# Masked attention: products of queries and keys for four heads by chunks, with minima chunk by chunk

### What does this kernel compute?

```
qkv = x @ Wqkv + bqkv                 # x: (1354, 128), after a layernorm
q, k, v = jnp.split(qkv, 3, axis=-1)  # each split into 4 heads of 32
scores = jnp.einsum('hnd,hmd->hnm', qh, kh) * 32 ** -0.5
scores = scores + graph_bias * adj[None]
scores = jnp.where(adj[None] == 0, -1e9, scores)
attn = jax.nn.softmax(scores, axis=-1)
out = jnp.einsum('hnm,hmd->hnd', attn, vh)
return out.transpose(1, 0, 2).reshape(n, d) @ Wout + bout
```

### What does the change do?

The products are made chunk by chunk for all four heads of a tile: of a tile's 12 products, six are made in the first step and six in the second, each in the next of six banks, and each waits for the minimum that frees its bank. VectorE takes a minimum for each chunk, and after a tile's second step one reduction makes the minima of the four heads from the twelve. The exponentials of a tile wait for that reduction; ScalarE takes two of them ahead of the even pair's copies, one after the second copy and one after the fourth. TensorE turns a pair two steps after its products, instead of one. The masked scores have eight slots instead of four.

```
-    slots, turned_slots, blocks = 4, 8, 12
+    slots, turned_slots, blocks, score_banks = 4, 8, 12, 6
+    masked_slots, chunks = 8, len(CHUNKS)
...
+        def score_units(p):
+
+            for u in range(6 * p, 6 * p + 6):
+                t, c, hd = u // (heads * chunks), u // heads % chunks, u % heads
+                yield u, t, c, hd
...
                 def score(p):
-                    t, first = (2 * p) // heads, (2 * p) % heads
                     if p == 0:
                         pe.wait_ge(k_kept, 3)
                         pe.wait_ge(q_kept, 3)
-                    else:
-                        pe.wait_ge(maxed, 2 * p)
-                    for c, (a, wd) in enumerate(CHUNKS):
-                        for hd in (first, first + 1):
-                            mm = nc.tensor.matmul(core.ps[:, 3 * (hd % 2) + c, 0:wd],
-                                                  q[group(hd), t * P:(t + 1) * P], kf[group(hd), a:a + wd],
-                                                  start=True, stop=True)
-                    mm.then_inc(scored, 1)
+                    for u, t, c, hd in score_units(p):
+                        wait(pe, maxed, u - score_banks + 1)
+                        a, wd = CHUNKS[c]
+                        nc.tensor.matmul(core.ps[:, u % score_banks, 0:wd], q[group(hd), t * P:(t + 1) * P],
+                                         kf[group(hd), a:a + wd], start=True, stop=True).then_inc(scored, 1)
...
-                for p in range(pairs + 3):
+                for p in range(pairs + 4):
                     if p < pairs:
                         score(p)
-                    if p >= 1:
-                        for u in units.of(p - 1):
+                    if p >= 2:
+                        for u in units.of(p - 2):
                             turn(u)
...
-                for p in range(1, pairs + 3):
-                    if p <= pairs:
-                        for k in (2 * p - 2, 2 * p - 1):
-                            act.wait_ge(maxed, k + 1)
...
-                    for u in units.of(p - 1):
-                        if units.acts(u):
...
+                def exponential(k):
+                    act.wait_ge(topped, k // heads + 1)
+                    if k >= slots:
+                        prev = units.at[(k - slots) // 2, (k - slots) % 2, 2]
+                        act.wait_ge(turned, prev + 1)
+                    nc.scalar.activation(probs[:, k % slots, 0:N], masked[:, k % masked_slots, :], ACT.Exp,
+                                         bias=neg_max[:, k:k + 1], scale=-1.0,
+                                         accum_out=sums[:, k:k + 1]).then_inc(exp_made, 1)
+
+                for p in range(pairs + 2):
+                    if p < pairs and p % 2 == 0:
+                        exponential(2 * p)
+                        exponential(2 * p + 1)
+                    for i, u in enumerate([u for u in units.of(p) if units.acts(u)]):
...
+                        keep(act, act_copy(nc), u, kept_act)
+                        if p < pairs and p % 2 == 0 and i % 2 == 1:
+                            exponential(2 * p + 2 + i // 2)
...
-                def biggest(k):
...
+                def biggest(u, t, c, hd):
+                    k = heads * t + hd
+                    a, wd = CHUNKS[c]
+                    dve.wait_ge(scored, u + 1)
+                    if c == 0:
+                        dve.wait_ge(bias_made, t + 1)
+                        wait(dve, exp_made, k - masked_slots + 1)
+                    nc.vector.tensor_tensor_reduce(masked[:, k % masked_slots, a:a + wd], core.ps[:, u % score_banks, 0:wd],
+                                                   bias[:, t % 2, a:a + wd], 1.0, 3e38, ALU.add, ALU.min,
+                                                   smallest[:, t, hd, c:c + 1]).then_inc(maxed, 1)
+
+                def smallest_of_all(t):
+                    dve.wait_ge(maxed, heads * chunks * (t + 1))
+                    nc.vector.tensor_reduce(neg_max[:, heads * t:heads * (t + 1)], smallest[:, t], AX.X,
+                                            ALU.min).then_inc(topped, 1)
...
-                for p in range(pairs + 4):
+                for step in range(pairs + 5):
+                    p = step - 1
                     if p >= 2:
                         for u in units.of(p - 2):
...
-                    if p < pairs:
-                        biggest(2 * p)
-                        biggest(2 * p + 1)
+                    if step < pairs:
+                        for unit in score_units(step):
+                            biggest(*unit)
+                        if step % 2 == 1:
+                            smallest_of_all(step // 2)
```

More of the change, by code:

```diff
@@ L1319, in masked_attention @@
         links, edge, bias = sb("links", [P, 3, NP]), sb("edge", [P, NP]), sb("bias", [P, 2, NP])
-        masked, probs = sb("masked", [P, slots, N]), sb("probs", [P, slots, NP])
+        masked, probs = sb("masked", [P, masked_slots, N]), sb("probs", [P, slots, NP])
+        smallest = sb("smallest", [P, T, heads, chunks])
         turned_probs = sb("turned_probs", [P, turned_slots, blocks, P])
@@ L1325, in masked_attention @@
         (loaded, adj_in0, adj_in1, adj_in2, made, v_made, q_kept, k_kept, v_kept, small, edge_made, bias_made, scored,
-         maxed, exp_made, turned, kept_act, kept_dve, inv_made, inv_spread, mixed_made, cleared, x_added) = core.sems(
+         maxed, topped, exp_made, turned, kept_act, kept_dve, inv_made, inv_spread, mixed_made, cleared, x_added) = core.sems(
             *[f"{name}_{s}" for s in (
                 "loaded", "adj_in0", "adj_in1", "adj_in2", "made", "v_made", "q_kept", "k_kept", "v_kept", "small",
-                "edge_made", "bias_made", "scored", "maxed", "exp_made", "turned", "kept_act", "kept_dve", "inv_made", "inv_spread",
+                "edge_made", "bias_made", "scored", "maxed", "topped", "exp_made", "turned", "kept_act", "kept_dve", "inv_made", "inv_spread",
                 "mixed_made", "cleared", "x_added")])
@@ L1461, in _ @@
                 act.wait_ge(cleared, 1)
-                for p in range(1, pairs + 3):
-                    if p <= pairs:
-                        for k in (2 * p - 2, 2 * p - 1):
-                            act.wait_ge(maxed, k + 1)
[L1466 to L1471, removed]
-                    for u in units.of(p - 1):
-                        if units.acts(u):
[L1474 to L1477, removed]
+                def exponential(k):
[11 more added lines that the diff above has]
+                    for i, u in enumerate([u for u in units.of(p) if units.acts(u)]):
+                        if u[2] == 2 and u[0] >= 2:
+                            t = (u[0] - 2) // 2
+                            wait(act, mixed_made, t - 1) if u[0] % 2 == 0 else wait(act, x_added, t - 1)
+                        keep(act, act_copy(nc), u, kept_act)
+                        if p < pairs and p % 2 == 0 and i % 2 == 1:
+                            exponential(2 * p + 2 + i // 2)
             @block.vector
@@ L1493, in make_bias @@
                     dve.wait_ge(edge_made, t + 1)
-                    wait(dve, maxed, heads * (t - 1))
+                    wait(dve, maxed, heads * chunks * (t - 1))
                     nc.vector.scalar_tensor_tensor(out=bias[:, t % 2, :], in0=links[:, t % 3, :],
@@ L1555, in _ @@
                                                        accum_out=core.totals[:, t:t + 1]).then_inc(x_added, 1)
[L1556 to L1559, removed]
-                    if p < pairs:
-                        biggest(2 * p)
-                        biggest(2 * p + 1)
+                    if step % 2 == 0 and step // 2 + 1 < T:
+                        make_edge(step // 2 + 1)
+                    if step % 2 == 1 and (step + 1) // 2 < T:
+                        make_bias((step + 1) // 2)
+                    if step < pairs:
[3 more added lines that the diff above has]
+                            smallest_of_all(step // 2)
 class ScoreParts:
```

### What did one profiled run look like?

The page is one execution under the profiler, slowest core; times in us unless marked ns, Lnnn a source line. Parts: engine busy times, 40 slices in busy tenths (PEclk is TensorE's granted clock), DMA queues, the critical chain, the costliest instruction groups (busy, mean ns, idle before and its releaser), DMA issues. The chain is left out here.

```text
span 1149.6 us, 19407 instructions
## 1 busy us (share of the span) xinstructions
PE 924.9 (80%) x7245; PEld 698.1 (61%) x7249; DVE 830.3 (72%) x2089; ACT 598.4 (52%) x1054; POOL 66.8 (6%) x64
## 2 busy tenths in 40 slices
PE   6678878478869985776669889899989999977990
PEld 2238737477866754565535669667746666653990
DVE  6878388998985869999974869422467777746652
ACT  4513478821335346888845347453347666650560
POOL 0000001000000010000000000000000000001773
PEclk9999999889888997989978979899989999998995
DMA  1000005442005200000014300200040110014223
GB/s 31 1 1 1 1 10 197 136 150 79 1 1 210 105 12 1 2 1 2 1 36 180 107 4 1 75 1 1 1 140 31 48 52 27 1 48 140 52 52 100
DMA packets 31468, 58.52 MB, mean 51 GB/s; under 512 B 7167, under 2 KB 20974, under 8 KB 31374
## 3 DMA queue, kind: packets, MB, share of 16 engines
q1 hardware_dynamic: 28114, 52.78, 13.7%
q0 software_dynamic: 1856, 3.80, 1.4%
q10 hardware_dynamic: 1404, 0.69, 0.2%
HBM read 53.95 MB, written 3.31 MB: 50 GB/s over the span
## 5 line engine op out<-in xcount | busy, mean ns | idle before, releaser
L996 PE MATMUL psum<-ident,g_probs 128*128 128x128 f32 x605 | 85.8, 296 | 49.5 <-ACT g_probs L1087 43.0
L66 PE MATMUL psum<-x,ident 128*128 128x512 f32 x160 | 89.4, 720 | 41.0 <-PEq L60 29.8
L996 PEld LDWEIGHTS psum<-ident,g_probs 128*128 128x128 f32 x605 | 73.4, 152 | 58.6 <-ACT g_probs L1087 50.5
L1129 DVE CUSTOM_DVE_ANT_0 g_masked<-g_dst,link_mask 128x1354 f32<-128x1354 f32 x55 | 85.7, 1558 | 9.4 <-ACT g_dst L1054 9.4
L1135 DVE SCALAR_TENSOR_TENSOR g_masked<-g_dst,g_neg_src,g_masked 128x1354 f32<-128x1354 f32 x55 | 89.4, 1625 | 1.1
L66 PEld LDWEIGHTS psum<-x,ident 128*128 128x128 f32 x160 | 36.3, 235 | 85.8 <-issue 85.8
L515 DVE SCALAR_TENSOR_TENSOR x<-psum,comb,x 128x128 f32<-128x128 f32 x176 | 48.6, 344 | 53.3 <-PE psum L465 53.3
L1087 ACT ACTIVATE g_probs<-g_masked,g_neg_max 128x1354 f32<-128x1354 f32 x55 | 78.1, 1419 | 15.2 <-DVE g_masked L1135 12.9
L800 ACT ACTIVATE g_turned_probs<-psum 128x512 f32<-128x512 f32 (+2 forms) x90 | 48.4, 585 | 61.0 <-PE psum L1423 54.9
L1423 PE MATMUL psum<-ident,g_probs 128*128 128x128 f32 x484 | 70.9, 285 | 7.4 <-ACT g_turned_probs L800 6.5
L1504 DVE CUSTOM_DVE_ANT_0 g_masked<-psum,g_bias 128x1354 f32<-128x1354 f32 x44 | 67.1, 1563 | 10.8 <-PE psum L1383 10.8
(11 more groups left out here) (452 smaller groups left out, 1949.8 us busy)
## 6 DMA issues: line engine op xcount, KB each, us to landing
g_adj_t<-in_adj_t SPq DMA_DIRECT2D x22, 704.0 KB, 4.1
t_links<-in_adj SPq DMA_DIRECT2D x22, 704.0 KB, 6.7
g_links<-in_adj SPq DMA_DIRECT2D x11, 704.0 KB, 4.1
f_stock<-in_f_w SPq DMA_DIRECT2D x16, 256.0 KB, 5.0
f_w1s<-in_f_w SPq DMA_DIRECT2D x8, 128.0 KB, 2.5
f_w2s<-in_f_w SPq DMA_DIRECT2D x8, 128.0 KB, 2.7
f_n_rows<-n SPq DMA_DIRECT2D x1, 704.0 KB, 7.7
x<-in_x SPq DMA_DIRECT2D x1, 640.0 KB
```

The source lines that it names most:

```text
L66: self.nc.tensor.matmul(self.ps[:, bank, :], self.ident[:], self.x[:, 0:4, :].rearrange("p t c -> p (t c)"), start=True, stop=True)
L996: mm = nc.tensor.transpose(core.ps[:, 3 * (k % 2) + j // 4, (j % 4) * P:(j % 4 + 1) * P], probs[:, k % probs_slots, j * P:(j + 1) * P], co ...
L1129: nc.vector.tensor_tensor_reduce(masked[:, k % masked_slots, :], dst[:, hd, :], here, bend, -3e38, ALU.add, ALU.max, row_max[:, k:k + 1]). ...
```

### How long did it take before?

| | |
|---|---|
| time, median of 3 runs | 1149.31 us (1146.75 to 1151.5) |
| profiled execution, its own time | 1151.43 us |
| its span | 1149.6 us |
| TensorE busy (matmul) | 924.9 us, 80% |
| VectorE busy | 830.3 us, 72% |
| ScalarE busy | 598.4 us, 52% |
| mean granted TensorE clock | 0.919 of full speed |
| first and last minimum of this attention | start at 852.4 and 1010.8 us |
| exponentials of this attention (ScalarE) | 44, mean 1422 ns, 62.2 us in all |

### What was predicted before the run?

A chain through exponentials, copies, mixing products, bias and minima was to bound the kernel at 14.9 us per tile against 14.70; ten periods add 2 us, the stage's end a few more. Forecast 1152 us, range 1141 to 1162.

### Did it help?

Run time stayed within half a per cent, down by 0.44%.

The kernel became faster, by a little: the median is 1145.37 us (1139.04 to 1196.65) against 1150.26 us (1145.37 to 1151.71) in the same comparison. The ratio is 0.9956 with a 95% interval of 0.9942 to 0.9971, that is 3.3 to 6.7 us less; the 1196.65 us is a single disturbed run, which the ratio leaves out. The profiled execution has a span of 1138.3 us, 11.3 us less than the one of before, but most of that is not the change. The windows view shows it, here for the stretch from the start to this attention's first mask row (line L1489 before, L1497 after), first of before, then of after. The program ahead of that row is the same in both; the counts differ by a few because the row falls at a slightly different place in it.

The account below looks back on a forecast made before the run.

Parts of the forecast that it names:

- the bias: VectorE's making of the next tile's bias, in the chain ahead of the odd step's minima; priced at 1.68 us.
- the sum: The forecast's addition of the links through ScalarE, TensorE and VectorE for one tile: 14.9 us against 14.70 us.
- TensorE is the bound before the change: In the masked attention stage TensorE and its two turn banks set the pace, busy 13.64 of 14.70 us.
- The saving on TensorE: Query-key products in bursts of 4+2 and 2+4 take 1.7 and 1.4 us, saving about 1.9 us per tile.
- A chain replaces TensorE: In the changed stage a chain becomes the bound, as exponentials wait for the minima of all four heads; 14.9 us.
- odd minima: VectorE's minima in the odd step of a tile: 2 x 0.67 + 4 x 0.46 = 3.2 us.
- The chain is 14.9 us: Links from two exponentials through copies, mixing products, bias and minima to the reduction sum to 14.9 us per tile.
- the small product: A product VectorE makes in the chain after its two copies and before the bias; about 0.3 us.
- The hops: Put in one term with ScalarE's first copy, which frees the bank for the mixing products; together 0.8 us.
- The period before is 14.70 us: One tile of four heads before the change was taken as 14.70 us and set against the 14.9 us chain.
- The ends of the stage: The last tile's exponentials and turns add a few microseconds more than the earlier stop of the minima gives back.
- The other side: If copies and exponentials overlap better, TensorE's 12.8 us sets the pace, about 1132 us; chance of faster 0.22.

### Why was the prediction wrong?

The main cause of the outcome: four heads side by side took 1.39 us a tile off TensorE, which had set the period of 15.07 us (13.95 us of work and 1.1 us of waits for the copies that free the two banks in which it turns the probabilities). Only 0.67 us of it reached the period, because a chain through VectorE and ScalarE, new with this change, closes in 14.40 us. Over the ten intervals between the eleven tiles it is 8.1 us less: 6.7 us by the steady period, the rest mostly by shorter last intervals. The first exponential starts 12.7 us after the stage's first product instead of 5.9 us, and with it the first mixing products (turned probabilities by values) come 3.2 us later; so the stage gained 4.9 us and the kernel 0.44%. With two heads side by side and all the rest of the change kept, the period went back to exactly 15.07 us; with four heads and the bias moved out of the chain, it fell to 13.65 us.

The step that failed is the comparison of the new chain with the old period. The forecast set a chain of 14.9 us against a period of 14.70 us and so expected a small loss; the old period was 15.07 us and the chain closed in 14.40 us, so it was a gain. The measured time, 1145.4 us, lies in the stated range of 1141 to 1162 us all the same, but the range was wide and the sum pointed the other way. Step by step:

- *TensorE is the bound before the change.* Right. Moving VectorE's bias in the kernel before left the period at 15.07 us.
- *The saving on TensorE is about 1.9 us a tile.* Too large. The two bursts of products took 1.99 and 1.68 us, not 1.7 and 1.4, and busy time fell by 1.39 us. The three lengths lie on one line: bursts with 1354, 1024 and 842 columns one behind the other took 2.54, 1.99 and 1.68 us, that is 1.68 ns a column and 0.27 us fixed (an estimate; the profile models the ends of products). The forecast's 1.7 and 1.4 us are what the columns alone give, set against a measured 2.54 us that has the fixed part in it; 2.54 us scaled by columns would have given 1.9 and 1.6 us, a saving of 1.6 us. The Trainium skill, in "TensorEngine Tiling (Array Packing)", section "PSUM Bottleneck", says that tiling speeds up TensorE but not the emptying of PSUM. The trace agrees in kind: VectorE's busy time per tile did not fall but rose, from 11.8 to 12.4 us in the steady tiles.
- *A chain replaces TensorE: reduction, two exponentials, first copy, mixing products, VectorE's copies, bias, odd minima.* Right, link by link; it is the chain that the trace shows, and with the bias alone moved out of it the period fell by 0.75 us, so it was the limit.
- *The chain is 14.9 us.* Too long by 0.5 us; measured 14.40. From the reduction's start to the first copy it took 3.03 us (forecast 2.9 and the reduction's 0.2), to the mixing products 0.63 (0.8), to the end of VectorE's copies 5.82 (5.8), the small product and the bias 1.89 (1.98), the odd minima 3.03 (3.2). The hops were priced too high and the minima too: the 82 ns read of a minimum runs beside the next minimum, so a minimum of 512 columns costs 0.61 us and one of 330 columns 0.42 us, not 0.67 and 0.46.
- *The period before is 14.70 us.* This turned the sign. 14.70 us was the width of a window put by hand on the trace; start to start, the mixing products of neighbouring tiles lie 15.07 us apart (905.03 and 920.11 us). A chain of 14.9 us is shorter than that, so even the forecast's own sum said 0.2 us less a tile, 2 us faster over ten, not 2 us slower; with the chain at 14.40 it is 6.7 us.
- *The ends of the stage cost a few microseconds.* Right in kind: the first mixing products come 3.2 us later, and the last two intervals give about 1.5 us of that back, beyond what the shorter period saves in them. With two heads side by side, so with the old period, the stage was 2.0 us longer than before.
- *The other side: if copies and exponentials overlap better, TensorE's 12.8 us sets the pace, and the kernel takes 1132 us.* With the chain cut by the moved bias TensorE does set the pace, but at 13.65 us: 1.1 us of waits for the copies stay beside its 12.54 us of work, as they stood beside 13.95 us before the change.

What stays open: with two heads side by side the whole kernel was 0.38% to 1.0% slower than before (4.4 to 11.5 us), and the stage of the profiled execution explains 2.0 us of it; with the bias moved as well it was 2.8 to 7.5 us slower, with the same stage. With four heads and the bias moved it was 5.5 to 11.4 us faster, while the stage gained 11.6 us. So these kernels lost some microseconds outside the stage's own account. The stretch ahead of the stage, with the same instructions, took between 841 and 849 us in the profiled executions, and the record has one lead: in that comparison the kernel before ran at a median granted clock of 0.923, the changed kernel with two heads, with the bias moved or with both at 0.915 to 0.919, and among the executions of each kernel the longer ones tend to have the lower clock. In the steady tiles that the traces show the clock was 1.00, full speed, in every kernel, so the periods are not touched by this. Whether the clock is the whole of the difference, and why it was lower, is not shown.

### What carries over to other kernels?

Take a period from the trace as the distance between two starts of the same instruction in neighbouring tiles, before any sum is set against it; an error of 0.4 us in it is worth 4 us over ten tiles here, most of the whole gain. When the busiest engine gets shorter, add up the ring of waits that the new order closes; the period was the longer of the two in each kernel here; work that nobody needs yet, as the bias of the next tile, belongs in the wait of its engine and not in that ring. Compare the stage that was changed by itself: unchanged stretches of two executions differed here by more than the change was worth. Start it at an instruction that the change does not move and no transfer holds up: a mark that waited for a transfer shifted the stage by 1.5 us.

### What did the runs show of the hardware?

Four kernels with different orders on VectorE, two of them also on ScalarE, had steady periods of 15.06 to 15.08 us, as long as TensorE's work in a tile was 13.95 us; so a difference of 0.1 us in the steady period of this stage can be read from a single trace.

The twelve products of a tile, each 32 rows deep, took 5.08 us with two heads side by side and 3.67 us in bursts of four and two. The Trainium skill ("TensorEngine Tiling (Array Packing)", section "Key Properties") says that such tiles work independently and in parallel; the trace agrees. But in six banks four heads fit for one chunk and only two for the next, so the columns that follow one another shrank from 2708 to 1866, and the time did not fall to half.
